# Attention with both pairs of row maxima ahead of the weighted sum, heads on two halves of the rows, and small work moved off VectorE

## The edit

The query and key stacks hold even heads of a group of four on rows 0 to 31 and odd heads on rows 64 to 95, loaded by eight transfers per stage where there were four; a matmul of the maxima reads the 62 rows of its half where it read 126. The order in a slot is score, maxima, score, maxima, score, weighted sum, score, where it was score, maxima, score, weighted sum, score, maxima, score. The reciprocal of the denominators goes from VectorE to GpSimd as a power of -1, and so do both additions of epsilon ahead of the inverse square roots. The router's mask is no longer an operation of its own (a comparison goes into the product that followed), and the 1 that was added to the tanh there is added by ScalarE.

```diff
-        STACK_LOADS = 2 * 2
+        STACK_LOADS = 2 * 2 * 2
 def stack_load(eng, n, side, a, tiles, done):
-            r = 2 * DH * a
-            into = stack[side][n.p][r:r + 2 * DH, :, :, tiles].rearrange("r k g n x -> r (k g) (n x)")
-            eng.dma_start(into, there.rearrange("u j k g x -> (u j) (k g) x")[
-                :, :, tiles.start * P:tiles.stop * P]).then_inc(done, 16)
+            for e in range(2):
+                r = HALF * e + 2 * DH * a
+                into = stack[side][n.p][r:r + 2 * DH].rearrange("r k (h e) n x -> r e k h n x", e=2)[:, e, :, :, tiles]
+                eng.dma_start(into.rearrange("r k h n x -> r (k h) (n x)"),
+                              there.rearrange("u j k (h e) x -> e (u j) (k h) x", e=2)[
+                    e, :, :, tiles.start * P:tiles.stop * P]).then_inc(done, 16)
 # GpSimd
 def inverse_std(n):
+                pool.wait_ge(ln_aggr, n.at(TILES, TILES))
+                ...
+                pool.tensor_scalar(vareps[:], meanvar[:, :, 1:2], LN_EPS, None, ALU.add).then_inc(ln_eps, 1)
 def context(s, tau):
+                pool.wait_ge(o_out, s.at(TILES, tau + 1))
+                pool.tensor_tensor(rden[:], oT[:, :, DH:DH + 1], minusone[:], ALU.pow).then_inc(den_done, 1)
 def context_norm(s, tau):
+                pool.wait_ge(c_aggr, s.at(TILES, tau + 1))
+                apart(pool)
+                pool.tensor_scalar(cvareps[:], cmv[:, 1:2], LN_EPS, None, ALU.add).then_inc(c_eps, 1)
 # ScalarE, logits
                     act.activation(esig[:], aff[:], ACT.Tanh, scale=0.5).then_inc(esig_done, 1)
+                    act.wait_ge(esig_done, n.at(2, 1))
+                    act.activation(esig[:], esig[:], ACT.Copy, bias=1.0).then_inc(esig_done, 1)
 # TensorE, maxima
-                    op = pe.matmul(mxps[:, j % 2, k, :], stack[0][where.p][0:ZROWS, qt, g, at, :],
-                                   stack[1][where.p][0:ZROWS, :, g, at, :], start=True, stop=True)
+                    r = slice(HALF * k, HALF * k + ZROWS - HALF)
+                    op = pe.matmul(mxps[:, j % 2, k, :], stack[0][where.p][r, qt, g, at, :],
+                                   stack[1][where.p][r, :, g, at, :], start=True, stop=True)
 # TensorE, step
                     scores(s, tau, kt, 1)
+                    if pairs:
+                        maxima(s, *pairs[1])
+                    scores(s, tau, kt, 2)
                     ...                           # weighted, in its three cases
-                    scores(s, tau, kt, 2)
-                    if pairs:
-                        maxima(s, *pairs[1])
                     scores(s, tau, kt, 3)
 # VectorE
-                dve.tensor_scalar(vareps[:], meanvar[:, :, 1:2], LN_EPS, None, ALU.add).then_inc(ln_eps, 1)
-                dve.reciprocal(rden[:], oT[:, :, DH:DH + 1]).then_inc(den_done, 1)
-                dve.tensor_scalar(cvareps[:], cmv[:, 1:2], LN_EPS, None, ALU.add).then_inc(c_eps, 1)
-                dve.tensor_tensor(mask[:], dropped[:], biased[:], ALU.not_equal).then_inc(dve_r, 1)
-                dve.scalar_tensor_tensor(wsel[:], esig[:], 1.0, mask[:], ALU.add, ALU.mult).then_inc(dve_r, 1)
+                dve.scalar_tensor_tensor(wsel[:], dropped[:], DROPPED / 2, esig[:], ALU.is_le, ALU.mult).then_inc(dve_r, 1)
```

More of the change, by code:

```diff
@@ L33 @@
 SCALE = 8.0
+DROPPED = -3.0e38
 LN_EPS = 1e-5
@@ L51 @@
 ZROWS = KROWS - 2
+HALF = KROWS // 2
 BROWS = 2 * 32 + 1
@@ L249, in attention_phase @@
         oT = sb("a_oT", [P, CH, 32])
-        rden = sb("a_rden", [P, CH, 1])
+        rden, minusone = sb("a_rden", [P, CH, 1]), sb("a_minusone", [P, CH, 1])
         ctx_sb = sb("a_ctx", [P, D])
@@ L263, in attention_phase @@
         dropped = sb("a_dropped", [P, TILES, E0])
-        mask = sb("a_mask", [P, TILES, E0])
         esig = sb("a_esig", [P, TILES, E0])
@@ L559, in inverse_std @@
             def inverse_std(n):
+                pool.wait_ge(ln_aggr, n.at(TILES, TILES))
+                if not (isinstance(n.i, int) and n.i == 0):
+                    pool.wait_ge(xn_ready, n.at(TILES, 0))
+                apart(pool)
+                pool.tensor_scalar(vareps[:], meanvar[:, :, 1:2], LN_EPS, None, ALU.add).then_inc(ln_eps, 1)
                 pool.wait_ge(ln_eps, n.at(1, 1))
@@ L598, in router_weights @@
             def router_weights(s, n):
-                pool.wait_ge(dve_r, n.at(5, 5))
+                pool.wait_ge(dve_r, n.at(4, 4))
                 pool.tensor_tensor(cw[:], wsel[:], wrec[:].broadcast_to([P, TILES, E0]), ALU.mult
@@ L623, in _ @@
             constant_rows(pool, 0, 0)
-            pool.wait_ge(small, 2)
+            pool.wait_ge(small, 3)
             inverse_std(NONE)
@@ L700, in take @@
                         act.wait_ge(biased_done, n.at(1, 0))
-                        act.wait_ge(esig_done, n.at(1, 0))
+                        act.wait_ge(esig_done, n.at(2, 0))
                     op = act.activation(aff[:].rearrange("p t e -> p (t e)"), misc[:, :TILES * E0], ACT.Copy)
@@ L718, in take @@
                     if not n.first():
-                        act.wait_ge(dve_r, n.at(5, 2 - 5))
+                        act.wait_ge(dve_r, n.at(4, 1 - 4))
                     act.activation(esig[:], aff[:], ACT.Tanh, scale=0.5).then_inc(esig_done, 1)
+                    act.wait_ge(esig_done, n.at(2, 1))
+                    act.activation(esig[:], esig[:], ACT.Copy, bias=1.0).then_inc(esig_done, 1)
             for name, second in START:
@@ L889, in statistics @@
                     dve.bn_aggr(meanvar[:, t, :], stats[:, t, :]).then_inc(ln_aggr, 1)
-                dve.wait_ge(ln_aggr, n.at(TILES, TILES))
-                dve.tensor_scalar(vareps[:], meanvar[:, :, 1:2], LN_EPS, None, ALU.add).then_inc(ln_eps, 1)
             def normalise(n):
@@ L936, in context @@
                 dve.transpose(oT[:].rearrange("p c j -> p (c j)"), ops[:]).then_inc(o_out, 1)
-            def denominators(s, tau):
-                dve.wait_ge(o_out, s.at(TILES, tau + 1))
-                dve.reciprocal(rden[:], oT[:, :, DH:DH + 1]).then_inc(den_done, 1)
             def context_stats(s, tau):
@@ L951, in context_meanvar @@
                 dve.bn_aggr(cmv[:], cstats[:]).then_inc(c_aggr, 1)
-            def context_vareps(s, tau):
-                dve.wait_ge(c_aggr, s.at(TILES, tau + 1))
-                dve.tensor_scalar(cvareps[:], cmv[:, 1:2], LN_EPS, None, ALU.add).then_inc(c_eps, 1)
             def largest(n):
@@ L968, in choose @@
                 for t in range(TILES):
-                    dve.match_replace(dropped[:, t, :], best[:, t, :], biased[:, t, :], -3.0e38
+                    dve.match_replace(dropped[:, t, :], best[:, t, :], biased[:, t, :], DROPPED
                                       ).then_inc(drop_done, 1)
@@ L973, in chosen_weights @@
                 dve.wait_ge(drop_done, n.at(TILES, TILES))
-                dve.tensor_tensor(mask[:], dropped[:], biased[:], ALU.not_equal).then_inc(dve_r, 1)
-                dve.wait_ge(dve_r, n.at(5, 1))
-                dve.wait_ge(esig_done, n.at(1, 1))
+                dve.wait_ge(esig_done, n.at(2, 2))
                 if not (isinstance(n.i, int) and n.i == 0 and n.p == 0):
                     dve.wait_ge(pool_r, n.at(1, 0))
-                dve.scalar_tensor_tensor(wsel[:], esig[:], 1.0, mask[:], ALU.add, ALU.mult).then_inc(dve_r, 1)
+                dve.scalar_tensor_tensor(wsel[:], dropped[:], DROPPED / 2, esig[:], ALU.is_le, ALU.mult).then_inc(dve_r, 1)
             def weights(n):
-                dve.wait_ge(dve_r, n.at(5, 2))
+                dve.wait_ge(dve_r, n.at(4, 1))
                 dve.tensor_reduce(wsum[:], wsel[:], AX.X, ALU.add).then_inc(dve_r, 1)
-                dve.wait_ge(dve_r, n.at(5, 3))
+                dve.wait_ge(dve_r, n.at(4, 2))
                 dve.tensor_scalar(wsume[:], wsum[:], 2e-8, None, ALU.add).then_inc(dve_r, 1)
-                dve.wait_ge(dve_r, n.at(5, 4))
+                dve.wait_ge(dve_r, n.at(4, 3))
                 dve.reciprocal(wrec[:], wsume[:]).then_inc(dve_r, 1)
@@ L1017, in _ @@
             dve.memset(neghalf[:], -0.5).then_inc(small, 1)
+            dve.memset(minusone[:], -1.0).then_inc(small, 1)
             dve.memset(zeros[:], 0.0).then_inc(small, 1)
@@ L1057, in step @@
                         maximum(s, *pairs[1])
-                    if later and kt == 0:
-                        denominators(*before)
                     if kt == 0 and pairs:
@@ L1063, in step @@
                         context_stats(*before)
-                    if later and kt == 2:
-                        context_vareps(*before)
                     for name in slot(s, tau, kt):
@@ L1082, in _ @@
             last = Stage(PASSES - 1, 1)
-            for work in (context, denominators, context_stats, context_meanvar, context_vareps):
+            for work in (context, context_stats, context_meanvar):
                 work(last, TILES - 1)
```

## What the kernel has to compute

```python
q = x @ Wq + bq; k = x @ Wk + bk; v = x @ Wv + bv
q, k, v = (t.reshape(B * NUM_HEAD, -1, d) for t in (q, k, v))
attn = softmax(einsum('bqd,bkd->bqk', q, k) * 8.0)
ctx = einsum('bqk,bkd->bqd', attn, v).reshape(B, S, D) + x
ctx = (ctx - mean(ctx)) * rsqrt(var(ctx) + 1e-5)
s = ctx @ Wf + bf

aff = xf @ centroids.T
_, idx = top_k(aff + expert_biases, 8)
w = sigmoid(take_along_axis(aff, idx))
w = w / (sum(w) + 1e-8)          # scattered into cw, the weights of 64 experts
...                              # two mixtures of experts and a recurrent layer follow
```

## Baseline

| what | value |
|---|---|
| time, median of 3 runs | 1261.38 us (1258.7 to 1263.54) |
| profiled execution: its own time, its span | 1261.15 us, 1259.4 us |
| busy in the span: PE, DVE, ACT, POOL | 1036.6, 900.1, 765.4, 665.9 us |
| VectorE's reductions for the maxima, L916 | 306.2 us in 256 instructions |
| ScalarE's exponentials, L738 | 293.0 us in 512 instructions |
| matmuls of the maxima, L810 | 159.4 us in 512 instructions |

### Profiler output for the unedited kernel

One profiled execution on the slowest core, in us unless ns is written; L12 is line 12 of the kernel. 1 busy time (PEld: TensorE's weight loads), 2 busy tenths in 40 slices (PEclk: granted clock), 3 DMA queues, 4 the chain that ended last, 5 costly groups with the idle time before them and its releaser, 6 DMA issues. The chain is left out here.

```text
span 1259.4 us, 18713 instructions
## 1 busy us (share of the span) xinstructions
PE 1036.6 (82%) x5064; PEld 422.9 (34%) x5064; DVE 900.1 (71%) x1737; ACT 765.4 (61%) x1452; POOL 665.9 (53%) x658
## 2 busy tenths in 40 slices
PE   4689898989899998698888878888888844988855
PEld 3133333333333322233333333333333322544422
DVE  4798989999998998457787866787777641545533
ACT  1166676767676777577757656767676612666741
POOL 5422333332332223487787868787878731555563
PEclk9999999999999999899999997999999966999988
DMA  2454642404041315799886887797978516312115
GB/s 67 64 128 108 153 128 33 81 10 89 6 83 32 50 41 164 206 209 230 151 193 144 192 152 164 143 193 150 196 143 171 96 38 219 119 49 81 48 31 201
DMA packets 118643, 149.69 MB, mean 119 GB/s; under 512 B 18220, under 2 KB 72092, under 8 KB 118109
## 3 DMA queue, kind: packets, MB, share of 16 engines
q1 hardware_dynamic: 111740, 139.65, 50.1%
q0 software_dynamic: 6272, 8.94, 2.3%
q10 hardware_dynamic: 544, 0.13, 0.2%
HBM read 109.44 MB, written 40.04 MB: 119 GB/s over the span
## 5 line engine op out<-in xcount | busy, mean ns | idle before, releaser
L1380 POOL TENSOR_TENSOR m_hidl<-m_hid,m_hidh 128x512 f16<-128x512 f32 (+1 forms) x264 | 316.8, 1217 | 101.0 <-ACT m_hidh L1425 95.7
L738 ACT ACTIVATE a_probs<-a_score 128x512 f32<-128x512 f32 x512 | 293.0, 597 | 125.5 <-PE a_score L819 118.8
L916 DVE TENSOR_REDUCE a_mx<-a_mxps 128x2 f32<-128x1024 f32 x256 | 306.2, 1214 | 37.9 <-PE a_mxps L810 37.1
L1608 DVE TENSOR_TENSOR m_hid<-m_h,p_gates 128x512 f32<-128x512 f32 x256 | 172.6, 686 | 115.6 <-ACT m_h L1431 92.4
L1425 ACT ACTIVATE m_hidh<-m_hid 128x512 f16<-128x512 f32 (+1 forms) x264 | 163.8, 621 | 104.5 <-DVE m_hid L1608 102.8
L1431 ACT ACTIVATE m_h<-m_h 128x512 f32<-128x512 f32 (+1 forms) x264 | 153.1, 580 | 44.8 <-PE m_h L1519 35.7
L1899 POOL DMA_INDIRECT t_picked<-e_yrow,e_rows x88 | 87.0, 989 | 96.1 <-DVE e_yrow L2033 73.1
L831 PE MATMUL a_ops<-a_probs,a_vst 128*32 128x512 f32 x1024 | 136.4, 605 | 0.8 <-ACT a_probs L738 0.8
L1500 PE MATMUL m_y<-m_hidh,p_wdh 128*128 128x512 f16 (+1 forms) x264 | 101.9, 386 | 13.2 <-POOL m_hidl L1380 12.2
L2043 DVE SCALAR_TENSOR_TENSOR e_hidl<-e_h,e_hidh 128x468 f16<-128x468 f32 (+1 forms) x96 | 58.0, 605 | 76.6 <-ACT e_hidh L1917 60.4
L819 PE MATMUL a_score<-a_qstack,a_kstack 128*128 128x512 f16 x256 | 96.9, 384 | 8.5 <-ACT a_probs L738 6.9
(11 more groups left out here) (223 smaller groups left out, 1839.3 us busy)
## 6 DMA issues: line engine op xcount, KB each, us to landing
p_gates<-t_cw SPq DMA_DIRECT2D x256, 256.0 KB
t_slots<-p_blank SPq DMA_DIRECT2D x8, 723.9 KB
e_rows<-t_slots SPq DMA_DIRECT2D x8, 723.9 KB
t_qparts<-a_qparts SPq DMA_DIRECT2D x32, 128.0 KB
t_picked<-p_blank SPq DMA_DIRECT2D x8, 512.0 KB
p_raw<-up SPq DMA_DIRECT2D x8, 512.0 KB, 5.8
p_raw<-down SPq DMA_DIRECT2D x8, 512.0 KB, 5.8
p_gates<-t_picked SPq DMA_DIRECT2D x16, 256.0 KB, 4.3
```

The lines of the kernel that those rows point to most:

```text
L738: act.activation(probs[:, kt % 2, g, :], score[:, g % 2, :], ACT.Exp, scale=SCALE / (QS * QS)).then_inc(exp_done, 1)
L916: dve.tensor_reduce(mx[ahead % 2][:, j // 2, g:g + 2], mxps[:, j % 2, :, :], AX.X, ALU.max).then_inc(mx_done, 1)
L1380: pool.tensor_tensor(hidl[0:r0, k % r, :], hid[0:r0, k % r, :], hidh[0:r0, k % r, :], ALU.subtract).then_inc(lo_done, 1)
L1608: dve.tensor_tensor(hid[:, k % r, :], hps[:, k % HBANKS[s.layer], :], gates[:, (q // UPC[s.layer]) % (SLOTS * GROUP), :], ALU.mult).then_i ...
```

## Measured

Run time went up by 2.1%.

The changed kernel takes 1287.18 us (median of 8 runs, 1285.36 to 1292.06) against 1261.41 us: the ratio is 1.0211, 95% interval 1.0191 to 1.0231. It is slower by about 26 us, where 25 us less had been forecast. The profiled execution has a span of 1287.7 us. Nearly all of the loss lies in the attention phase: the first matmul of the mixture that follows starts at 543.0 us, before at 516.4 us.

A forecast was written before the change was run, and what follows sets the result against it. The prediction took VectorE and TensorE to bound the attention phase together. 18 us less VectorE work plus 12 us less waiting, minus 5 us for GpSimd's power, gave about 25 us gained: 1236 us, range 1212 to 1257 us.

The forecast's parts named there:

- the earlier second pair gives VectorE work sooner: Attention slots: with overlapping maxima matmuls, it was to remove 10 to 15 us of VectorE's 30 us of waiting for maxima.
- VectorE and TensorE bind together, and both are relieved: Attention phase: VectorE busy 91.6 and TensorE 92.7 of 100 us were taken as joint limits, both eased by the change.
- the pair of maxima overlaps, and half of its 153 us is room for TensorE: Attention phase: the two matmuls of each pair overlap; half of the 512 matmuls' 153 us becomes room for fills.
- VectorE loses nearly 18 us: VectorE's list: reciprocal and one addition in 32 tiles save 12.3 us, the mask in 8 stages 5.3 us.
- ScalarE's extra addition lies off the path: ScalarE in the attention phase: its added addition was claimed to lie off the path, with no cost counted.
- the power on GpSimd costs 5 us: Between transposed sums and VectorE's statistics: the 2.9 us power mostly fits, except in each stage's third tile; 5 us taken off.
- the strongest way to a loss: Late power in every tile: VectorE stands 1.3 us in 32 tiles, 42 us, about 1273 us; chance of slower 0.13.

## Review

### Why the prediction was wrong

**The main cause.** The new order of TensorE made the loss. With that order put back and all else of the change kept, the kernel took 1260.3 us, 0.23% less than before, where the change took 2.11% more; on the kernel before, the new order alone cost 1.41%. It works in two ways. First, the weighted sum of a tile now comes behind a second pair of maxima and a third score. VectorE transposes that sum between its two reductions and works in order, so in one such slot it stood 0.89 us at it, with the second pair ready behind it; the slot took 3.66 us in place of 3.05. Moving the transposition behind the second reduction in VectorE's list, with TensorE left as changed, brought the time from 1287.2 to 1266.6 us. Second, the third score waits for ScalarE, and the weighted sum, which had covered such waits, now lies behind it: the slot with the router's logits went from 3.67 to 4.62 us, also with the transposition moved. A smaller part lies at the projections: VectorE waited 10.9 us in 370 for the key's projection, and 1.2 us with the order put back. It was not tested by itself.

**Forecast: the earlier second pair gives VectorE work sooner.** This step failed, and it decided the sign. VectorE did wait less for maxima (15.6 us in 370 in place of 25.1), but I asked only what came earlier. What came later was the weighted sum, and the consumer that stood next in VectorE's list was waiting for just that: 21.4 us of new waits.

**Forecast: VectorE and TensorE bind together, and both are relieved.** This step failed too. A busy share of 92% on both was read as two limits. A plain slot, with neither a fill nor a transposition, takes 3.04 to 3.05 us in all the kernels measured here, with the old order or the new. In the slots read it is a loop: 1.08 us from a score through its exponential to the score that reuses the bank (237.59 to 238.67 us in the trace before), and 1.96 us of TensorE's list around it, the weighted sum's 1.0 us among it. Less work on VectorE does not shorten that loop.

**Forecast: the pair of maxima overlaps, and half of its 153 us is room for TensorE.** The overlap came: 0.60 to 0.39 us for a pair, 159.4 to 104.2 us busy in all. The room did not: from score to score 0.66 against 0.64 us, and with the row halves alone the kernel was 0.2% faster. The trace shows where it went: from start to start, each change between full and half rows takes 0.32 us, and the weights of a pair are no longer loaded ahead. In the trace of the change the loads of a pair start at 232.68 us, together with its matmuls, where before they started at 237.60 us, 0.22 us ahead of them. The Trainium skill, TensorEngine Tiling (Array Packing), Key Properties, says that a change of the tiling mode drains TensorE; these loads agree with that.

**Forecast: VectorE loses nearly 18 us.** The size came out near (its busy time fell from 900.1 to 884.1 us), in part by luck: the sum left out the 8 additions of epsilon of the first norm (3.3 us) and the router's product, which went from 9.4 to 3.4 us, while other work of VectorE took longer. As time it is worth less. With the order put back, the stages ahead of the last took 388.8 us in place of 398.2, 9.4 us less, and 3.2 us of that came with the row halves alone (395.1 us). But the last stage and the end of the phase got 8.2 us longer (64.6 in place of 56.4). So the kernel without the harmful order gained only 0.2%.

**Forecast: ScalarE's extra addition lies off the path.** With the old order it does: the slot with the logits takes 3.66 us with it and 3.67 without. With the new order that slot takes 4.62 us with the addition and 4.17 in the kernel with the new order alone, which lacks it. The difference of 0.45 us is near the 0.42 us that the addition takes; the addition was not tested by itself.

**Forecast: the power on GpSimd costs 5 us, or, as the strongest way to a loss, VectorE stands 1.3 us at it in every tile (1273 us).** Its time was forecast at 2.9 us and is 2.92. In the loop it hides: VectorE's statistics, which wait for it, wait 0.4 us in all in 370 us. So the rival did not happen, and the 5 us was near the cost by luck, as it was placed in the third tile of each stage. The power costs where nothing is left to hide it: putting the reciprocal back on VectorE shortened the last stage and the end by 5.7 us, and by 6.8 us with the old order. That did not lower the time of the changed kernel (1294.1 us), since the stages ahead lost 7.9 us, 4.7 of them in three slots where TensorE's granted clock fell to 0.50.

**What stays open.** Why the clock fell in those three slots is not shown: before the falls TensorE had waited 1.65 us, and once it waited 1.66 us with no fall. VectorE's one stand of 4.0 to 4.5 us, with the releaser "issue" (nothing that the profile shows), is in the profiles of all five kernels with the small work moved and in none of the three without. It comes each time between the second and the third of four passes, the one place where the program's loop jumps back. Why was not tried.

### What to carry to other kernels

When an operation moves ahead in one engine's list, ask which result moves back, and where its consumer stands in another engine's list: an engine that works in order stops at the late one, whatever is ready behind it. Then change both lists together, or move the operation that may wait behind the work that is ready: that alone took this kernel from 2.1% to 0.4% above the time before. A matmul pair made shorter is worth what the gap between its neighbours shrinks, not what its busy time shrinks.

### What the runs showed of the hardware that was not expected

- Two matmuls on different halves of the rows ran in 0.39 us in place of 0.60, yet between full-row matmuls they took the same place, 0.64 us in place of 0.66, since 0.32 us passed from start to start at each change of form.
- TensorE's granted clock fell behind some short waits and not behind others. With the change it waited 1.48 us for ScalarE, and the clock stayed at 1.00. With the reciprocal back on VectorE it waited 1.65 to 1.66 us at the same place in four stages; behind one of these waits the clock stayed at 1.00, and behind three it fell to 0.50 (1.2 GHz of 2.4) for 3.4 us, with a weighted sum of 1.91 us in place of 1.07 in one of them, and the slot took 1.5 to 1.6 us longer.
- In the changed kernel VectorE once stood 4.47 us, TensorE waited 2.38 us for it, and the granted clock was 0.50 over the 6 us behind that.
- GpSimd's power grows with the elements of a partition: 0.56 us for one, 1.03 us for four, 2.92 us for 16.
